# Graph network on one core: low parts subtracted by VectorE, and 1024 columns of the middle third widened by ScalarE

## The diff under test

The subtraction that makes `lo` moves from the GpSimd program to the VectorE program, behind VectorE's cast of the same row, with its waits changed to match; and `BY_ACT` of the middle third goes from 768 to 1024, so that VectorE's share of those 2048 columns goes from 1280 to 1024.

```diff
-BY_ACT = [1024, 768, 768]
+BY_ACT = [1024, 1024, 768]
...
 # GpSimd
                     if not 0 <= g < plain:
                         continue
-                    n, q, k = self.where(g)
-                    e.wait_ge(s["high"], g + 1)
-                    if g >= CUT_SLOTS:
-                        e.wait_ge(s["used"], g - CUT_SLOTS + 1)
-                    e.tensor_tensor(like(lo[:, g % CUT_SLOTS, :], n, k), piece(n, k), like(high[:, g % CUT_SLOTS, :].bitcast(F32), n, k),
-                                    ALU.subtract)\
-                        .then_inc(s["lo"], 1)
...
 # VectorE
                         if g >= CUT_SLOTS:
                             e.wait_ge(s["hi"], g - CUT_SLOTS + 1)
-                            e.wait_ge(s["lo"], g - CUT_SLOTS + 1)
                         e.tensor_scalar(like(high[:, g % CUT_SLOTS, :], n, k), piece(n, k, I32), HIGH_BITS, None, ALU.bitwise_and)\
                             .then_inc(s["high"], 1)
                         e.wait_ge(s[f"row{g % row_slots}"], g // row_slots * 16 + 16)
                         if g >= WIDE_SLOTS:
                             e.wait_ge(s["used"], g - WIDE_SLOTS + 1)
                         widen(e.tensor_copy, g, BY_ACT[q], THIRD_PAIRS[q][1] * PAIR).then_inc(s["wide_dve"], 1)
+                        e.wait_ge(s["high"], g + 1)
+                        e.tensor_tensor(like(lo[:, g % CUT_SLOTS, :], n, k), piece(n, k), like(high[:, g % CUT_SLOTS, :].bitcast(F32), n, k),
+                                        ALU.subtract).then_inc(s["lo"], 1)
```

## The program it belongs to

```python
# layer 0, three times:           h = h + segment_sum(h[src], dst); two dense layers, batch norm, relu
# layer 1: attention-gated messages, segment_sum, one GRU step, batch norm
# layer 2: encoder; five times:   m = h @ w; agg = segment_sum(m[src], dst); h = GRU(agg, h); decoder
# layer 3:                        segment_sum(h[src], dst) @ W.T + b
edge_index = jnp.stack([src, dst])
h = jnp.maximum(_layernorm(x, axis=-1), 0.0)
x = x + _L0_gnn_ref(h, edge_index, ...)
...
x = x + _L3_gnn_ref(h, edge_index, L3_gnn_W, L3_gnn_b)
```

## Where the time went without the edit

| | us |
|---|---|
| time, median of 3 (lowest to highest) | 4062.27 (4062.26 to 4062.91) |
| profiled execution, its own time | 4062.36 |
| its span in the profile | 4060.0 |
| TensorE matmuls (PE) busy | 3727.4 (92%) |
| VectorE (DVE) busy | 3118.8 (77%) |
| ScalarE (ACT) busy | 2452.0 (60%) |
| GpSimd (POOL) busy | 1336.7 (33%) |

### Profiler output for the unedited kernel

How to read it: one execution, slowest core, us unless ns; L and a number is a source line. 1 busy time by engine, 2 the same in 40 slices (tenths; PEclk the granted TensorE clock), 3 DMA queues, 4 the chain that set the end, 5 groups by cost and what they waited for, 6 DMA issues and landing times.

```text
span 4060.0 us, 59938 instructions
## 1 busy us (share of the span) xinstructions
PE 3727.4 (92%) x17068; PEld 2915.6 (72%) x17068; DVE 3118.8 (77%) x5632; ACT 2452.0 (60%) x4604; POOL 1336.7 (33%) x1931
## 2 busy tenths in 40 slices
PE   0138889999999999999899999999999999999999
PEld 0126678888888644555688888888888888888887
DVE  9999956677687777877668767877876876786685
ACT  1129956656656787787565555555565555566655
POOL 0011145534545310000361343244244234446624
PEclk9999999999999999999899999999999999999999
DMA  2029954545543322221144444444444445434344
GB/s 64 0 102 365 364 179 135 160 136 142 160 125 104 92 72 73 74 62 53 59 114 119 123 136 130 122 136 130 123 132 137 119 117 141 122 100 111 116 134 135
DMA packets 320447, 509.08 MB, mean 125 GB/s; under 512 B 118819, under 2 KB 187164, under 8 KB 319735
## 3 DMA queue, kind: packets, MB, share of 16 engines
q1 hardware_dynamic: 299484, 452.24, 39.0%
q0 software_dynamic: 7696, 46.93, 3.2%
q10 hardware_dynamic: 12938, 6.05, 0.7%
HBM read 396.98 MB, written 43.87 MB: 109 GB/s over the span
## 4 chain that ended last, share of the span: by engine, by line
PE 50%; issue 0%; ACT 0%; DVE 0%; POOL 0%; ACTq 0%; POOLq 0%
PE ps L2226 41%; PE ps L2342 3%; PE ps L2343 3%; PE ps L2345 1%; PE ps L2344 1%; PE ps L2372 0%; PE ps L2258 0%; PE ps L2328 0%; PE ps L2367 0%; PE ps L2264 0%; PE ps L2249 0%; ACT wide L2065 0%; PE ps L2241 0%; PE ps L2383 0%; PE ps L2193 0%
## 5 line engine op out<-in xcount | busy, mean ns | idle before, releaser
L2226 PE MATMUL ps<-wide,hi 128*128 128x512 f32 (+2 forms) x5537 | 2148.5, 390 | 21.2 <-issue 9.6
L2226 PE MATMUL ps<-wide,lo 128*128 128x512 f32 (+2 forms) x5537 | 2075.9, 379 | 0.0
L2065 DVE CAST wide<-ring 128x1536 fp32r<-128x1536 uint8 (+2 forms) x1274 | 1310.7, 1029 | 492.4 <-PE ps L2226 487.9
L2226 PEld LDWEIGHTS ps<-wide,hi 128*128 128x128 f32 x5537 | 1041.9, 188 | 226.2 <-issue 31.0
L2226 PEld LDWEIGHTS ps<-wide,lo 128*128 128x128 f32 x5537 | 1043.1, 188 | 189.1
L2065 ACT CAST wide<-ring 128x768 fp32r<-128x768 uint8 (+1 forms) x1274 | 1153.5, 905 | 3.2 <-DMA ring<-count 2.4
L2435 ACT CAST hi<-high 128x128 fp32r<-128x128 f32 x1274 | 381.3, 299 | 1042.8 <-PE ps L2226 621.8
L2164 POOL TENSOR_TENSOR lo<-hN,high 128x128 fp32r<-128x128 f32 x686 | 563.3, 824 | 754.4 <-PE ps L2226 438.6
L2164 POOL TENSOR_TENSOR lo<-hB,high 128x128 fp32r<-128x128 f32 x588 | 495.4, 843 | 751.2 <-PE ps L2226 492.5
L2222 PE MATMUL ps<-hN,hB 128*128 128x512 f32 (+1 forms) x1274 | 526.2, 570 | 5.6 <-DVE aggT L2398 4.2
L2428 ACT ACTIVATE hN<-aggT,source_scores 128x512 f32<-128x512 f32 (+1 forms) x637 | 428.9, 695 | 119.0 <-PE ps L2222 87.8
(11 more groups left out here) (244 smaller groups left out, 3384.6 us busy)
## 6 DMA issues: line engine op xcount, KB each, us to landing
ring<-count SPq DMA_DIRECT2D x490, 320.0 KB, 3.0
ring<-count SPq DMA_DIRECT2D x441, 256.0 KB, 2.7
ring<-count SPq DMA_DIRECT2D x490, 224.0 KB, 2.6
wide<-aggT POOLq DMA_DIRECT2D x49, 896.0 KB, 6.4
count<-aggT SPq DMA_DIRECT2D x49, 800.0 KB, 4.0
hB<-mid SPq DMA_DIRECT2D x192, 32.0 KB, 1.9
hN<-mid SPq DMA_DIRECT2D x192, 32.0 KB, 1.9
hB<-squares SPq DMA_DIRECT2D x96, 32.0 KB, 2.2
```

The source lines that it names most:

```text
L2065: return copy(wide[:, g % WIDE_SLOTS, c0:c1].rearrange("p (t u f) -> p t u f", u=2, f=P), rows[:, g % row_slots, c0:c1].rearrange("p (t f ...
L2226: ins = e.matmul(ps[:, c, 0:size], part[:, g % CUT_SLOTS, :], wide[:, g % WIDE_SLOTS, w0:w0 + size], start=k == 0 and part is hi, stop=k = ...
```

## Forecast, written ahead of the run

TensorE was taken to set the pace, with matmuls unchanged; VectorE's costs and savings about cancel, and gaps shrink by perhaps 1 to 2 us, so no change: 4061 us, range 4052 to 4070 us.

## On the chip

New time over old: 0.9964, so close to no change.

The changed kernel takes 4046.78 us (median of 6 runs, 4045.62 to 4049.24) against 4061.22 us before (6 runs, 4059.35 to 4062.91): a ratio of 0.9964, 95% interval 0.9953 to 0.9974, or 14.4 us less. The forecast was 4061 us, in a range that began at 4052.

A forecast was written before the change was run, and what follows sets the result against it.

The forecast's parts named there:

- the long stretch of the later rounds: 1850 us of the later rounds, where TensorE was said to set the pace, busy 1839.63 us before the change.
- The trade on VectorE: VectorE pays about 370 us for subtractions, regains 311 us on casts and 100 to 150 us on masks; ends about level.
- three rows of buffers: Between VectorE's low part and TensorE; they should keep 291 ns of delay from reaching the matmuls.
- The loss through VectorE that the forecast sought in the last thirds: VectorE delivers the low part late in one row of four of 441: 32 us, for 4094 us; slower 0.10.
- most of those wait for chains that the change does not shorten: Said of TensorE's gaps, at most some 11 us in the long stretch and 19 us in the short one.
- gaps shrink by perhaps 1 to 2 us, nothing else reaches the end: The forecast's sum for TensorE's gaps, from which it forecast no change, 4061 us.
- both stretches whose gaps the forecast read: 1850 us of the later rounds and 210 us in which the second flow starts; TensorE busy 1839.63 and 191.32 us.
- gaps at the starts and ends of flows: Would need to close for a gain over 0.2%; faster was given 0.14.
- Bounds of 11 us and 19 us: The most that could be won from TensorE's gaps in the 1850 us and the 210 us stretch.

## Looking back

### Why the prediction missed the gain

The main cause of the measured gain of 14.4 us: before, the low part of a row stood behind inverse-root chains in GpSimd's program (six to eight small instructions that normalise a chunk of the leaving layer, of the second flow's entry or of the decoder, and that took 2.8 to 5.1 us ahead of the rows that came late), and TensorE waited for it: 14 rows started 13.3 us later in all than after the change. With VectorE's subtraction used only in the 122 rows right behind such a chain, the kernel took 4050.08 us, 10.7 us less than before; with it used in all rows but those, and 1024 columns in the middle third, 4061.92 us, as before. The 1024 columns alone gave 4057.04 us, 3.8 us less. Of that, 1.5 us stand at five matmuls just behind VectorE's copies of finished sums; where the rest lies stays open. The two parts sum to 14.5 us, but no run had only the 122 rows and the columns together.

- That TensorE sets the pace in the long stretch of the later rounds was right: it is busy 1836.47 of 1840.38 us there after the change.
- The trade on VectorE was forecast well. The subtraction was put at 291 ns a row, or 370 us, and took 286 to 287 ns, 364.7 us in all. The casts were to give back 311 us and gave back 1310.7 - 1002.0 = 308.7 us. The masks were to give back 100 to 150 us and fell from 422.2 to 276.3 us, by 146 us. VectorE's busy time went from 3118.8 to 2907.4 us, more than these terms sum to; instructions that overlap count once in it, and some tensor operations of the gated update also got shorter (537 to 418 ns in 144 of them).
- That three rows of buffers absorb the 291 ns by which the low part now follows the cast held in the changed kernel but for some 0.4 us a round (two matmuls that came 0.20 us later). It did not hold with 768 columns in the middle third, where the cast takes 1482 ns: the low part then ended 0.10 us ahead of late matmuls, and the kernel took 4062.88 us. The loss through VectorE that the forecast sought in the last thirds, with 4094 us, was thus real, but in the middle thirds, and the 1024 columns prevent it.
- The step that failed: "most of those wait for chains that the change does not shorten", and with it "gaps shrink by perhaps 1 to 2 us, nothing else reaches the end". The chains are indeed not what the change shortens. It takes the low part out from behind them, and that was not weighed: the forecast asked what VectorE gains and loses, and not what stood ahead of the subtraction in the program that it left. TensorE's idle time in the long stretch fell from 10.4 to 3.9 us, not by 1 to 2 us. Five of the 14 late rows lie near the end of the first flow, ahead of both stretches whose gaps the forecast read. It named gaps at the starts and ends of flows as the only way to a gain over 0.2%, and gave a gain a chance of 0.14 without asking what would close them. Of the 16.7 us between the two profiled executions, 9.6 us lie in the long stretch, 2.1 us in the chunks of the leaving layer, 1.6 us at the start of the second flow, 1.1 us in matmuls at the low clock around 1365 us and 2.2 us ahead of 1150 us, where the cause stays open.
- The trace of before had the answer. Its waits of TensorE at the products of sources and counts showed 9.6 us in nine waits that ended with "issue", which names no releaser; the instruction that ended 0.10 us earlier, on GpSimd, was the low part in all nine. Bounds of 11 us and 19 us were read off for the gaps, and what ended each gap was left unasked.

### What to carry to other kernels

When work moves off an engine that runs its program in order, ask what stood ahead of it there, and not only what it costs where it goes: here a subtraction of 0.45 us waited for chains of 2.8 to 5.1 us, and 122 rows of 1274 carried three quarters of the gain. Average load hides this, since GpSimd was busy for only 33% of the span. Where the profile ends a wait with "issue" on the engine that sets the pace, look at which input finished just before it, on every engine that feeds it.

### What the runs showed of the hardware

GpSimd's small instructions stretch while VectorE casts. Of eight instructions on 128x2 elements in one chain of the kernel before, the power took 0.71 us, four more that ran beside no cast took 0.19 to 0.20 us, and those that began at 3840.32, 3842.26 and 3844.43 us, each 0.03 to 0.06 us after a VectorE cast of 0.95 to 0.96 us, took 1.06, 0.98 and 1.02 us. The other way round, VectorE's mask fell from a mean of 328 to 217 ns when the subtractions left GpSimd, and to 216 ns where they left it with the 768 columns kept. The Trainium skill, in "SBUF — State Buffer", section "SBUF: two separate sides", says that VectorE in a two-port mode and GpSimd share a port pair that one of them holds for a whole instruction; the trace agrees, with about 1.0 us beside a cast against 0.2 us without.

The cast of 1280 columns takes longer than that of 1536: 1482 against 961 ns in the kernel before (392 and 441 of them), and 1024 columns take 693 ns. The operand is cut into pairs of 128 columns, five of them in 1280, four in 1024 and six in 1536. The Trainium skill, in "VectorE: DVE Perf Modes", section "What auto-detection actually checks", says that a one-source operation takes its two-port mode where the outermost dimensions of source and destination are both even or equal; the five pairs of the source fit this if the destination, which lies in one run of 1280, counts as one row. No run here varied the shape at the same number of columns.

The longest of the gaps was followed by a stretch at half the clock. In the kernel before, TensorE stood idle for 1.96 us up to the matmul of 3723.05 us, behind an inverse-root chain; from about 3724.4 us it was granted half its clock, the 1.2 GHz level. Busy time and granted clock of that stretch in the kernel before:

```profile
core 0: us, PE busy (x) PEld busy (x) DVE busy (x) ACT busy (x) POOL busy (x), PEclk, DMA share, GB/s
...
3724.40:3727.70 3.30, 3.30 (x11) 2.63 (x10) 1.10 (x2) 1.03 (x2) 1.05 (x2) 0.50 0.45 114
```

Matmuls of 512 columns followed one another at 0.43 us there and at 0.23 us in the changed kernel. From the matmul that starts at 3724.27 to the one at 3727.80 us it took 3.53 us, and 1.96 us for the same matmuls in the changed kernel: 1.6 us more. With the 1024 columns alone the same gap of 1.95 us was again followed by half the clock. With VectorE subtracting in all rows but those behind a chain the gap was the same, and the clock stayed at the 2.4 GHz level. So the cost does not come every time, and that the gap brings it on is not shown.
